# First eight chunks transposed on TensorE, statistics one chunk ahead, weights in contiguous blocks

**Profile.** One profiled execution on the slowest core, in us unless ns is written; L12 is line 12 of the kernel. 1 busy time (PEld: TensorE's weight loads), 2 busy tenths in 40 slices (PEclk: granted clock), 3 DMA queues, 4 the chain that ended last, 5 costly groups with the idle time before them and its releaser, 6 DMA issues.

```text
span 1379.8 us, 26583 instructions; the slowest of 8 cores (1363.2 to 1379.8 us)
## 1 busy us (share of the span) xinstructions
PE 1279.7 (93%) x9088; PEld 593.2 (43%) x9088; DVE 866.4 (63%) x1501; ACT 260.4 (19%) x513; POOL 237.5 (17%) x180
## 2 busy tenths in 40 slices
PE   0489999999999999999999999999999999999987
PEld 0134444444444444444444444444444444444443
DVE  2587555666666676666666666666676667655443
ACT  0122111221222122222212221221222122211100
POOL 8600101101110111011111111110111011101112
PEclk9978888999999999999999999999999999999999
DMA  9994443544455455445545554454445443432333
GB/s 210 186 146 103 105 113 90 131 108 112 129 135 116 104 131 134 105 112 131 131 108 118 127 133 106 110 134 120 112 117 136 121 110 87 104 89 65 85 97 107
DMA packets 262514, 162.85 MB, mean 118 GB/s; under 512 B 220912, under 2 KB 237296, under 8 KB 262384
## 3 DMA queue, kind: packets, MB, share of 16 engines
q1 hardware_dynamic: 245744, 152.76, 46.0%
q0 software_dynamic: 16640, 8.39, 5.1%
HBM read 85.56 MB, written 33.55 MB: 86 GB/s over the span
## 4 chain that ended last, share of the span: by engine, by line
PE 75%; DVE 12%; issue 6%; ACT 2%; DMA 2%; DVEq 1%; SPq 1%; ACTq 0%
PE bG L305 26%; PE bG L334 16%; PE bG L338 16%; PE bG L318 10%; DVE sc_sb L514 4%; DVE att_tok L530 3%; ACT esc L453 2%; PE bN L375 2%; DMA xn_fm<-xn_pre 2%; PE bN L407 2%; PE bS L363 1%; DVE esc L505 1%; PE bN L351 1%; DVE x_res L564 1%; DVE rec_t L526 1%
## 5 line engine op out<-in xcount | busy, mean ns | idle before, releaser
L305 PE MATMUL bG<-xn_fm,wt_Wk 128*128 128x512 bf16 x1024 | 248.6, 388 | 46.7 <-DMA xn_fm<-xn_pre 46.7
L453 ACT ACTIVATE esc<-bG 128x512 bf16<-128x512 f32 x256 | 152.6, 597 | 666.9 <-PE bG L305 666.9
L505 DVE TENSOR_SCALAR esc<-esc 128x512 bf16<-128x512 bf16 x256 | 137.9, 539 | 221.8 <-ACT esc L453 221.8
L305 PE MATMUL bG<-xn_fm,wt_Wq 128*128 128x512 bf16 x1024 | 251.7, 391 | 12.1 <-DVE phi_k L507 7.0
L318 PE MATMUL bG<-wt_Wv,xn_fm 128*128 128x512 bf16 x1024 | 252.3, 391 | 0.0
L334 PE MATMUL bG<-m_sb,xn_fm 128*128 128x512 bf16 x1024 | 246.8, 385 | 0.0
L338 PE MATMUL bG<-wt_Wo,att_fm 128*128 128x512 bf16 x1024 | 245.2, 383 | 0.0
L210 POOL CAST s_bf<-s_f 128x520 bf16<-128x520 f32 x60 | 37.1, 619 | 1108.9 <-DVE s_f L546 950.0
L552 DVE TENSOR_TENSOR x_res<-bG,x_res 128x512 f32<-128x512 f32 x128 | 88.5, 692 | 153.4 <-PE bG L338 152.8
L305 PEld LDWEIGHTS bG<-xn_fm,wt_Wk 128*128 128x128 bf16 x1024 | 95.3, 99 | 153.3 <-issue 65.0
L514 DVE TENSOR_TENSOR sc_sb<-bS,mask 128x1024 bf16<-128x1024 f32 x128 | 155.5, 1215 | 7.2 <-PE bN L375 6.7
(11 more groups left out here) (36 smaller groups left out, 560.1 us busy)
## 6 DMA issues: line engine op xcount, KB each, us to landing
x_ln<-x SPq DMA_DIRECT2D x64, 512.0 KB, 6.3
x_res<-x SPq DMA_DIRECT2D x64, 512.0 KB, 6.9
y<-x_res SPq DMA_DIRECT2D x64, 512.0 KB, 3.1
pk_tok<-phi_k SPq DMA_TRANSPOSE x512, 2.4
wt_Wk<-Wk POOLq DMA_DIRECT2D x4, 512.0 KB, 26.0
wt_Wq<-Wq POOLq DMA_DIRECT2D x4, 512.0 KB, 45.4
wt_Wv<-Wv POOLq DMA_DIRECT2D x4, 512.0 KB, 56.9
wt_Wo<-Wo POOLq DMA_DIRECT2D x4, 512.0 KB, 70.0
```

Source lines behind the costliest of these rows:

```text
L305: mm = pe.matmul(bG[g][:, :], wt[w][:, kc, 128 * i:128 * (i + 1)], xn_fm[M % 3][:, kc, :], start=(kc == 0), stop=(kc == 7))
L453: act.activation(esc[t % 4][:, :], bG[bank["qk", M, u]][:, :], AF.Exp).then_inc(act_exp, 1)
L505: dve.tensor_scalar(e[:, :], e[:, :], 1.0, None, ALU.min).then_inc(dve_min, 1)
```

**Timings so far.**

- time, median of 2 runs: 1373.17 us (1367.08 to 1379.26)
- profiled execution's own time: 1381.31 us
- its span, slowest core (core 7): 1379.8 us, granted clock 0.968
- its fastest cores (5 and 1): 1363.2 and 1363.4 us, granted clock 0.989
- TensorE busy: 1279.7 us, 93%
- VectorE busy: 866.4 us, 63%
- ScalarE busy: 260.4 us, 19%
- GpSimd busy: 237.5 us, 17%

**Reference program.**

```python
x = L0_attn_x                                   # (32, 2048, 1024) float32
xn = layernorm(x)                               # over the last axis, no scale or shift
# linear attention, 16 heads of 64
q, k, v = xn @ Wq.T, xn @ Wk.T, xn @ Wv.T
phi_q, phi_k = elu(q) + 1, elu(k) + 1
# causal, step by step: S += phi_k v^T; z += phi_k
#   out = phi_q S / (phi_q . z + EPS)
att = out @ Wo.T + bo
# complex layer whose 512x512 weights are unfolded from two small cores
ffn = [xr @ Wr.T - xi @ Wi.T + br, xr @ Wi.T + xi @ Wr.T + bi]
y = x + att + ffn
```

**Patch.** TensorE transposes chunks 0 to 7 through an identity matrix into PSUM (`bS`, unused until slot 0), and ScalarE copies them into `xn_fm`; later chunks go through the DMA as before. Ahead of the loop, the statistics of chunk j+1 are issued before the normalization of chunk j. Every block of weights becomes contiguous in a partition, and Wv and Wo come in two blocks each instead of four. The two bias rows are loaded after the x loads of chunks 4 to 7, and an identity is loaded ahead of the mask.

```diff
+NB = {"Wk": 4, "Wq": 4, "Wv": 2, "Wo": 2}
...
-    w_d = {k: nc.dram_tensor(k, [4, 128, 8, 256], F32, kind="ExternalInput").ap() for k in WN}
+    w_d = {k: nc.dram_tensor(k, [NB[k], 128, 8, E // NB[k]], F32, kind="ExternalInput").ap() for k in WN}
...
-        wt = {k: sb(f"wt_{k}", [128, 8, 1024], BF16) for k in WN}
+        wt = {k: sb(f"wt_{k}", [128, NB[k], 8, E // NB[k]], BF16) for k in WN}
...
+        PT = 2 * MC
...
-                    for q in range(4):
-                        gp.dma_start(wt[k][:, :, 256 * q:256 * (q + 1)], w_d[k][q]).then_inc(w_in[k][q], 16)
+                    for q in range(NB[k]):
+                        gp.dma_start(wt[k][:, q, :, :], w_d[k][q]).then_inc(w_in[k][q], 16)
...
 # sync engine
+                sp.dma_start(ident[:, :], cd["c_ident"]).then_inc(small_in, 16)
                 sp.dma_start(mask[:, :], cd["c_mask"]).then_inc(small_in, 16)
...
-                sp.dma_start(bias[:, :], bo_d.broadcast_to((128, E))).then_inc(bias_in, 16)
-                sp.dma_start(x_res[0][:, :], bri_d.broadcast_to((128, E))).then_inc(bias_in, 16)
...
                 for j in range(4):
-                    xnT(j)
+                    sp.wait_ge(dve_xn, j + 1)
                     load_ln(j + 4)
+                sp.dma_start(bias[:, :], bo_d.broadcast_to((128, E))).then_inc(bias_in, 16)
+                sp.dma_start(x_res[0][:, :], bri_d.broadcast_to((128, E))).then_inc(bias_in, 16)
...
-                    if 4 <= c + 8 < NCH:
+                    if PT <= c + 8 < NCH:
                         xnT(c + 8)
...
 # tensor engine
+                def xnT(j):
+                    pe.wait_ge(dve_xn, j + 1)
+                    await_(pe, act_xnfm, j - 1)
+                    to = bS[:, 512 * (j % 2):512 * (j % 2 + 1)].bitcast(BF16)
+                    for ic in range(8):
+                        t = pe.transpose(to[:, 128 * ic:128 * (ic + 1)],
+                                         xn_pre[j % 2][:, 128 * ic:128 * (ic + 1)], ident[:, :])
+                    t.then_inc(pe_xnT, 1)
...
-                    if u == 0:
-                        pe.wait_ge(xnT_in[0], 16 * (2 * M + 2))
-                        pe.wait_ge(xnT_in[1], 16 * (2 * M + 2))
+                    if u == 0 and M < PT // MC:
+                        pe.wait_ge(act_xnfm, 4 * M + 4)
+                    elif u == 0:
+                        pe.wait_ge(xnT_in[0], 16 * (2 * M + 2 - PT // 2))
+                        pe.wait_ge(xnT_in[1], 16 * (2 * M + 2 - PT // 2))
...
+                pe.wait_ge(small_in, 32)
+                for j in range(4):
+                    xnT(j)
                 pe.wait_ge(pool_init, 3)
...
                         v_proj(c + 1, 1)
+                    if 4 <= c + 8 < PT:
+                        xnT(c + 8)
...
 # scalar engine
+                def xn_evac(j):
+                    cc = j % MC
+                    act.wait_ge(pe_xnT, j + 1)
+                    act.copy(xn_fm[j // MC][:, :, 128 * cc:128 * (cc + 1)],
+                             bS[:, 512 * (j % 2):512 * (j % 2 + 1)].bitcast(BF16)
+                             .rearrange("p (kk t) -> p kk t", t=128)).then_inc(act_xnfm, 1)
...
-                for j in range(5):
-                    rstd_of(j)
+                rstd_of(0)
+                for j in range(4):
+                    rstd_of(j + 1)
+                    xn_evac(j)
...
                         v_copy(c + 1, 1)
+                    if 4 <= c + 8 < PT:
+                        xn_evac(c + 8)
...
 # vector engine, normalize(j)
-                    await_(dve, xnT_in[j % 2], 16 * (j // 2))
+                    if j - 2 < PT:
+                        await_(dve, pe_xnT, j - 1)
+                    else:
+                        dve.wait_ge(xnT_in[j % 2], 16 * ((j - PT) // 2))
...
-                for j in range(5):
-                    stats(j)
+                stats(0)
+                for j in range(4):
+                    stats(j + 1)
                     normalize(j)
+                normalize(4)
                 dve.wait_ge(g_in, 64)
-                dve.wait_ge(small_in, 16)
+                dve.wait_ge(small_in, 32)
```

More of the change, by code:

```diff
@@ L28, in _consts @@
     t = np.arange(128)[None, :]
-    return {"c_mask": (s <= t).astype(BF16NP)}
+    return {"c_ident": np.eye(128, dtype=BF16NP), "c_mask": (s <= t).astype(BF16NP)}
 def build(n_seq, n_mac):
@@ L84, in build @@
         epsc = sb("epsc", [128, 1], F32)
+        ident = sb("ident", [128, 128], BF16)
         mask = sb("mask", [128, 128], BF16)
@@ L99, in build @@
         bias_in = sem("bias_in")
-        w_in = {k: [sem(f"{k}_in{q}") for q in range(4)] for k in WN}
+        w_in = {k: [sem(f"{k}_in{q}") for q in range(NB[k])] for k in WN}
         xln_in = [sem(f"xln_in{i}") for i in range(4)]
@@ L106, in build @@
         y_out = [sem(f"y_out{i}") for i in range(4)]
+        pe_xnT = sem("pe_xnT")
         pe_qk = sem("pe_qk")
@@ L116, in build @@
         act_rstd = sem("act_rstd")
+        act_xnfm = sem("act_xnfm")
         act_exp = sem("act_exp")
@@ L304, in qk @@
                     for kc in range(8):
-                        mm = pe.matmul(bG[g][:, :], wt[w][:, kc, 128 * i:128 * (i + 1)], xn_fm[M % 3][:, kc, :],
+                        mm = pe.matmul(bG[g][:, :], wt[w][:, i // 2, kc, 128 * (i % 2):128 * (i % 2 + 1)], xn_fm[M % 3][:, kc, :],
                                        start=(kc == 0), stop=(kc == 7))
@@ L313, in v_proj @@
                     if c == 0:
-                        pe.wait_ge(w_in["Wv"][2 * half], 16)
-                        pe.wait_ge(w_in["Wv"][2 * half + 1], 16)
+                        pe.wait_ge(w_in["Wv"][half], 16)
                     await_bank(g)
@@ L318, in v_proj @@
                         mm = pe.matmul(bG[g][:, :], xn_fm[m % 3][:, kc, 128 * cm:128 * (cm + 1)],
-                                       wt["Wv"][:, kc, 512 * half:512 * (half + 1)],
+                                       wt["Wv"][:, half, kc, :],
                                        start=(kc == 0), stop=(kc == 7))
@@ L327, in out_proj @@
                     if b == 0:
-                        pe.wait_ge(w_in["Wo"][2 * half], 16)
-                        pe.wait_ge(w_in["Wo"][2 * half + 1], 16)
+                        pe.wait_ge(w_in["Wo"][half], 16)
                         pe.wait_ge(pool_m, POOL_M)
@@ L337, in out_proj @@
                     for ic in range(8):
-                        mm = pe.matmul(bG[g][:, :], att_fm[b % 2][:, ic, :], wt["Wo"][:, ic, 512 * half:512 * (half + 1)],
+                        mm = pe.matmul(bG[g][:, :], att_fm[b % 2][:, ic, :], wt["Wo"][:, half, ic, :],
                                        start=False, stop=(ic == 7))
@@ L358, in scores @@
                     await_(pe, dve_mask, 2 * c + hf)
+                    if c == 0 and hf == 0:
+                        pe.wait_ge(act_xnfm, PT)
                     pe.wait_ge(dve_phi, 16 * m + 16)
@@ L627 @@
         w = np.asarray(inputs[f"L0_attn_{k}"])
-        shared[k] = np.ascontiguousarray(w.reshape(4, 256, 8, 128).transpose(0, 3, 2, 1))
+        shared[k] = np.ascontiguousarray(w.reshape(NB[k], E // NB[k], 8, 128).transpose(0, 3, 2, 1))
     shared["bo"] = np.asarray(inputs["L0_attn_bo"]).reshape(1, E)
```

**Predicted.** At the start TensorE was taken as bound by a serial chain of normalizations and transposing DMAs, its first matmul waiting 46.7 us. Starting near 25.5 gains 21 us, taken as 20: 1373 - 20 = 1353 us, range 1341 to 1364.

**Outcome.** About level: a run takes 0.49% more time than it did.

The changed kernel takes 1382.81 us in the median of 37 runs, the kernel before 1379.76 us in the median of 36 runs beside it: a ratio of 1.0049, 95% interval 1.0031 to 1.0068. The 20 us forecast as a gain are not there, and the time lies above the range. The profiled execution took 1383.94 us, with a span of 1382.1 us on core 2.

A forecast was written before the change was run, and what follows sets the result against it.

The forecast's parts named there:

- The 20 us forecast as a gain: Whole kernel: a start 21 us earlier, taken as 20 us off 1373 us; over 2% faster was given 0.22.
- Chunk 4 lands in 10.4 us: Start: chunk 4, loaded near 9.5 us once chunk 0 is normalized, lands at 20 us by the median landing of 10.4.
- the new wait: Start, VectorE: statistics of chunk 4 now stand before the normalization of chunk 3, and chunk 4's load awaits chunk 0's normalization.
- 25.5: Start: the us at which TensorE would start instead of 46.7, after chunk 4's landing, statistics, normalization, transposes and copy.
- Larger pieces should help: Weight loads: Wq, landing 45.4 us after issue, some 50 us, just when the third slot wants it, should come sooner.
- The stretch behind the start only moves forward: From TensorE's start to the second macro chunk's first matmul at 98.76 us: 52 us, VectorE's work unchanged, so only shifted.
- 1 to 3 us for the overlap of VectorE and GpSimd: Behind the earlier start: both build the small matrix at the same time, an estimated loss of 1 to 3 us.
- the route to no gain that the prediction feared: TensorE's clock: a denser start lowering it somewhat below the granted 0.968 would eat the 20 us, at 1375 us.

**Why the prediction was wrong.**

**The cause.** The change made the pieces in which the weights travel eight times larger, 4.3 KB instead of 504 bytes. The weights' queue and the queue of all other loads take turns on the DMA engines packet by packet: between 10 and 50 us both moved 1278 packets after the change, against 6469 and 6457 before it. So the larger packets took the time of the others: the load of the fifth chunk of x (chunk 4, counted from 0) needed 42 us instead of at most 12.2, VectorE stood 22 us for it, and the first projection started at 56.8 us instead of 46.7. With the old blocks and everything else of the change the kernel took 1357.0 us, 0.991 of the kernel before; with the new blocks alone it took 1399.9 us, 1.022 of it. With the large blocks kept, but three of the four weights held back until that chunk and the factors of the small matrix had landed, it took 1369.1 us, as long as the kernel before.

**Chunk 4 lands in 10.4 us.** This is the step that failed. The prediction saw the new wait (chunk 3 is normalized behind the statistics of chunk 4) and priced it with the median landing of the kernel before. But that landing was the result of a share of the DMA engines which the same change altered. In the changed kernel it was 42 us. With the old blocks back, no x load took more than 12.8 us and TensorE started at 27.4 us, where the prediction had 25.5 (its terms add up to 24.9): the rest of that sum was close. It left out one wait, for the identity and the mask, which TensorE needs for its first transpose: until 26.1 us in the changed kernel, 15.0 us with the old blocks. Chunk 4 came later both times, so this did not decide.

**Larger pieces should help.** The prediction expected them to bring the weights in time for the earlier start. They did what was meant, the weights of q (Wq) landed 29.3 us after its issue instead of 45.4, but nobody was waiting: in its first 260 us TensorE of the kernel before waited for no weight, and with the earlier start and the old blocks, for 1.0 us in its first 130. What was waited for, x and the transposed chunks, travelled in the other queue. The prediction took a transfer's speed as its own affair.

**The stretch behind the start only moves forward, with 1 to 3 us for the overlap of VectorE and GpSimd, which each build half of the small matrix.** The mechanism was named, the size was wrong. With the old blocks the stretch from the first to the second macro chunk (four chunks of x each) took 62.8 us, against 52.1 in the kernel before. VectorE's work on the small matrix there sums to 16.2 + 7.1 + 3.4 + 2.0 = 28.7 us over its four groups; with GpSimd's half held back until VectorE had done its own it fell to 11.0 + 5.5 + 2.8 + 1.2 = 20.5 us, and the stretch to 55.7 us. So the overlap cost about 7 us. In the kernel before, GpSimd was done at 61.6 us, 2 us after VectorE began. In the changed kernel the stretch took 60.9 us: the factors of the small matrix came late, GpSimd built its half from 42.9 to 85 us, and VectorE, which began at 70.7 us, was busy for 47.5 us of the stretch instead of 40.5. That this overlap is the whole of the 9 us there is argued from the trace; holding GpSimd back was tried with the old blocks only.

Even without the new blocks, then, the change was worth 12.1 us (1369.1 to 1357.0), not the 20 of the forecast. Some 8 of them show at the second macro chunk (88.4 to 90.2 us, against 96.7 to 98.8) and about 2 behind it; what shortened the time behind it, and the other 2, were not traced.

**The clock.** A lower clock of TensorE was the route to no gain that the prediction feared. In the profiled runs it went the other way: cores of the changed kernel were granted 0.985 to 0.991, while in the kernel before four cores stood at 0.83 between 125 and 250 us and lost some 10 to 14 us after the second macro chunk had begun (1277.7 to 1281.0 us from there to the end, against 1266.5 to 1267.9 on the other four). The median of the kernel before was 1379.8 us beside the changed kernel and 1369.1 us on the chip of the experiments. The clock probably makes this difference, and is then the main reason why a start that is 16 us later shows as 0.5%; but beside the changed kernel it is on record for the profiled execution of the kernel before alone, so this is not shown. Why the profile of the changed kernel shows no such stretch was not tried.

**The order of statistics.** Putting the statistics of chunk 4 behind the normalization of chunk 3 again let TensorE start at 33.5 us, yet the time was 1379.5 us: it stood after four units until VectorE, which waited for the same late chunk, came to its first feature map.

**What to carry to other kernels.**

Before making a background transfer's packets larger, look at which queue the waited-for loads are in: equal counts of packets in two queues that both have work are the sign that a larger packet in one is a longer wait in the other. A landing time read from a trace holds only as long as the other queue's traffic does. When a stage starts earlier, list what used to be finished by then on engines that share something with it; here GpSimd's work, done before, came to lie beside VectorE's.

**What the runs showed of the hardware.**

Two queues with work at the same time moved nearly equal counts of packets, whatever their size: between 10 and 50 us 6469 and 6457 in the kernel before, 1278 and 1278 in the changed kernel, 1201 and 1198 in the kernel before with the new blocks. Bytes are then shared as packet sizes are, 5.55 MB against 2.16 MB in the changed kernel. Where one queue ran empty the counts parted: 7789 and 1964 in the changed kernel with the old blocks.

VectorE's 128x512 float32 multiplication of two operands in SBUF took 0.69 us alone and up to 2.64 us beside GpSimd's additions and multiplications; in the mean 1014 ns with the overlap and 685 ns without. The Trainium skill, page "SBUF — State Buffer", section "SBUF: two separate sides", describes a port pair that a VectorE operation with two inputs in SBUF and a GpSimd operation take by an exclusive lock for a whole instruction, the other one waiting; the 2.64 us, which ended at 66.3 us, just after GpSimd's operation of 2.60 us had ended at 65.8 us, agrees with that.
